# Three attention layers of a decoder on one core: keys spread into head blocks and 17-column values, or queries with zeroed heads, 32-column values and four units scored at once

## The chip, the cores and the metric

The kernel runs on one core of one Trainium2 chip. The time is the device time of one execution in microseconds (us). Before the change it is 3211.93 us, the median of three runs (3211.18 to 3218.74). The core's engines work side by side, each through its own list of instructions, and wait for one another by semaphores: PE (TensorE, matmuls; its weight loads are shown as PEld), DVE (VectorE), ACT (ScalarE), POOL (GpSimd) and SP (which only starts DMAs here).

## The reference

Two decoder layers over 32 sequences of 128 tokens with 256 features, all in float32. Each attention has 16 heads of 16 features. The parts that the change touches:

```
# layer 0, self: groups of 64 queries see their own 64 keys (causal) and 32 cluster keys
w  = softmax(logits of token pairs);  ck, cv = weighted sums of k, v over pairs
qr, kcr, klr = rotary(q), rotary(ck), rotary(k)
p  = softmax(concat([qr @ kcr.T, qr @ klr.T]) / 4, with masked places at -inf)
y  = (p_c @ cv + p_l @ v) @ w_proj.T + b_proj
# layer 0, masked cross attention to ctx (masked places filled with -1e8)
# layer 1, cross attention to ctx without biases
p  = softmax(q @ k.T / 4);  out = (p @ v) @ Wo (+ bo)
```

Between and behind them stand layer norms, a quantised feed forward, a linear self attention with a feed forward, and a mixture of experts. The change doesn't touch those.

## The kernel before

The activations stay on the chip (`st.x`, 32 sequences of 128 rows by 256 columns). Each layer is a phase, and every phase goes through the 32 sequences in 8 groups of G = 4. A group has 16 units; a unit is 4 heads of one sequence, so 4 units make a sequence. Within a group the work is written out by hand in steps `s`: in steps 0 to 15 unit `s` is scored, its row maxima taken, its exponentials computed, turned (transposed through PE) two steps later and multiplied with the values two steps after that. In the steps from 16 on, the next group is prepared (normalised rows transposed, then the projections to q, k and v), while the last units run out. Every engine has the same steps in its own list, and runs through it in order.

- `attention_phase` serves the self attention. Its PE scores one unit at a step (L625 to L637): a bf16 matmul lays the causal mask into the bank (L633), and two matmuls (L634, L636) multiply 64 query rows each with `kbd`, a block of keys in which each head's 16 rows stand in columns of their own and all other places are zero. POOL builds `kbd` from `kT` (L501, 128x1280 elements, two heads' chunks per sequence). DVE takes the row maxima and subtracts them (L894, L897), ACT takes one exponential of the whole unit (L764), PE turns it (L665) and multiplies with the values, `v`, whose 17th column of ones gives the row sum (L679, 17 columns each). DVE divides (L908, L910), PE turns the result (L689), ACT keeps it and PE multiplies with `wo` (L696).
- `context_attention_phase` serves the masked and the cross attention. PE scores two units at once (`scores_pair`, L1168 and L1172) in two row tiles of 64 partitions; `kbd` is 128x512 here (L1035). The maxima stay apart (L1354) and enter the exponential as its bias, so ACT has four per unit, one a head (L1281). POOL adds up halves and quarters of the exponentials (L1058, L1066), DVE sums the rest and inverts it (L1389, L1393), POOL spreads the reciprocals over 16 columns (L1074, `spread_recips`), PE turns them (L1203, `turn_recips`), ACT keeps them (L1272), DVE scales the output (L1378) and PE multiplies with `wo` (L1210, `output_product`). The values are held in 48 columns a pair of heads (head, zeros, head), and 32 of them are used as weights at a time (L1193), so that four heads land in four column tiles.
- PSUM banks go round in rings. `wide` holds scores and projections: three banks in the self attention, four in the others. A unit's bank is free when its exponentials (in the self attention: its subtraction) are done.
- `load_phase` loads x in four DMAs, waits for all of them, then takes the statistics of the 32 sequences (L357, L360, L366 to L370).

## Time and profile before

| | |
|---|---|
| median of three runs | 3211.93 us |
| profiled execution, its own time | 3199.8 us |
| span of that execution | 3198.0 us |
| granted clock of PE over the span | 0.884 |
| PE, DVE, ACT, POOL busy | 2548.5, 1671.9, 1016.3, 1207.8 us |
| self attention, groups of | 68.3 us (scores of the first unit of a group at 282.88, 351.16, 419.43) |
| masked attention, groups of | about 50.3 us (774.27, 824.57, 874.62) |
| cross attention, groups of | about 50.8 us (2271.19, 2323.27, 2373.20) |

A busy time is the union of an engine's instructions, each from its start to its end; neighbours overlap, so an instruction's duration is longer than the distance to the next. For matmuls this distance is what counts. A float32 matmul of the program stands as two records in the trace, a transpose and a bf16 matmul as one. PEclk is the share of 2.4 GHz that PE was granted: 0.5 means the lower level of 1.2 GHz.

### The profile page before, as it was taken

How to read it: one execution, taken by the hardware profiler on the slowest of the kernel's cores; microseconds unless marked ns; L12 is line 12 of the kernel's file. 1: busy time of each engine (PE TensorE's matmuls, PEld its weight loads, DVE VectorE, ACT ScalarE, POOL GpSimd, SP SyncE). 2: the span in 40 equal slices, each digit the busy share in tenths (PEclk: the TensorE clock that was granted, in tenths of full speed). 3: DMA queues.
4: the chain of work that ended last, by engine and by line, in shares of the span. 5: the costliest groups of instructions: out<-in, count | busy, mean ns of one | idle time of the engine just before them, and what ended most of it. 6: DMA issues, size and time to landing. Idle time of an engine off the chain costs nothing. (4 is left out here: it accounts for less than half of the span.)

```text
span 3198.0 us, 50325 instructions
## 1 busy us (share of the span) xinstructions
PE 2548.5 (80%) x15166; PEld 1651.2 (52%) x15167; DVE 1671.9 (52%) x3722; ACT 1016.3 (32%) x2356; POOL 1207.8 (38%) x1393
## 2 busy tenths in 40 slices
PE   3999999788885556889989878868878850499997
PEld 1555555465553333566666656545555540266665
DVE  3666656566666888455555544545555525122222
ACT  0222222345453444233233221215454610122222
POOL 2443344457674223222232211125565604322222
PEclk9999999999997778888788889989999855699999
DMA  3000000100000000100000000000000083222222
GB/s 98 1 0 0 0 0 0 56 15 8 15 7 17 0 0 0 35 0 0 0 0 0 0 14 0 0 8 14 13 7 13 0 279 110 64 46 44 46 45 36
DMA packets 69210, 79.31 MB, mean 25 GB/s; under 512 B 7456, under 2 KB 64032, under 8 KB 69152
## 3 DMA queue, kind: packets, MB, share of 16 engines
q1 hardware_dynamic: 49088, 54.27, 5.6%
q0 software_dynamic: 13296, 17.77, 3.4%
q10 hardware_dynamic: 6768, 6.56, 0.6%
q8 instruction: 30, 0.49, 0.1%
q14 instruction: 28, 0.23, 0.0%
HBM read 47.11 MB, written 31.46 MB: 25 GB/s over the span
## 5 line engine op out<-in xcount | busy, mean ns | idle before, releaser
L2627 POOL DMA_INDIRECT out<-tile_result,tile_home x71 | 110.5, 1556 | 326.1 <-DVE tile_result L2729 321.1
L501 POOL TENSOR_TENSOR self_kbd<-self_kT,weights_even 128x1280 f32<-128x1280 f32 x64 | 184.1, 2895 | 112.0 <-ACT self_kT L745 93.5
L1785 POOL TENSOR_TENSOR perf_f<-perf_f,perf_floor 128x512 f32<-128x512 f32 x128 | 132.9, 1038 | 222.1 <-ACT perf_f L1957 222.1
L1281 ACT ACTIVATE mask_sc<-mask_wide_bank,mask_mx 128x128 f32<-128x128 f32 x512 | 147.7, 435 | 80.6 <-DVE mask_mx L1354 80.3
L2704 DVE TENSOR_TENSOR tile_y<-tile_silu,tile_up_bank 128x512 f32<-128x512 f32 x71 | 48.9, 688 | 230.0 <-PE tile_up_bank L2652 230.0
L1281 ACT ACTIVATE cross_sc<-cross_wide_bank,cross_mx 128x128 f32<-128x128 f32 x512 | 148.0, 416 | 48.1 <-DVE cross_mx L1354 47.2
L1849 PE MATMUL perf_wide_bank<-weights_odd,perf_qk 128*128 128x512 f32 x256 | 158.1, 716 | 3.4 <-DVE perf_f L2018 2.7
L1957 ACT ACTIVATE perf_f<-perf_f 128x512 f32<-128x512 f32 x128 | 80.6, 630 | 231.5 <-DVE perf_f L2018 231.5
L2652 PE MATMUL tile_gate_bank<-moe_w,tile_xT 128*128 x284 | 135.5, 600 | 0.3 <-issue 0.3
L2668 PE MATMUL tile_res_bank<-moe_w,tile_yT 128*128 x568 | 134.2, 379 | 0.0
L2014 DVE TENSOR_REDUCE perf_mx<-perf_wide_bank 128x8 f32<-128x512 f32 x128 | 87.9, 686 | 88.5 <-PE perf_wide_bank L1849 86.9
L2652 PE MATMUL tile_up_bank<-moe_w,tile_xT 128*128 x284 | 134.1, 595 | 0.0
L1354 DVE TENSOR_REDUCE cross_mx<-cross_wide_bank 128x4 f32<-128x512 f32 x128 | 83.6, 685 | 87.9 <-PE cross_wide_bank L1172 85.3
L764 ACT ACTIVATE self_sc<-self_sc 128x384 f32<-128x384 f32 x128 | 66.9, 523 | 195.9 <-DVE self_sc L897 195.9
L1354 DVE TENSOR_REDUCE mask_mx<-mask_wide_bank 128x4 f32<-128x512 f32 x128 | 83.7, 686 | 80.6 <-PE mask_wide_bank L1172 78.0
L2143 PE MATMUL mlp_outs_bank<-weights_even,mlp_hT 128*128 128x256 f32 x512 | 119.5, 397 | 1.0 <-ACT mlp_hT L2167 1.0
L1058 POOL TENSOR_TENSOR cross_folded<-cross_sc 128x256 f32<-128x256 f32 x128 | 92.9, 728 | 62.8 <-ACT cross_sc L1281 60.0
L2643 PE MATMUL tile_xT_bank<-ident,tile_rows 128*128 128x128 f32 x142 | 27.7, 277 | 110.1 <-DMA tile_rows<-slot_x 109.6
L2132 PE MATMUL mlp_hid_bank<-mlp_uT,weights_even 128*128 128x512 f32 x256 | 113.4, 602 | 0.9 <-ACT mlp_uT L2159 0.9
L2143 PEld LDWEIGHTS mlp_outs_bank<-weights_even,mlp_hT 128*128 128x128 f32 x512 | 102.7, 202 | 16.9 <-issue 1.9
L636 PE MATMUL self_wide_bank<-self_kbd,self_qT 128*64 128x384 f32 x256 | 110.0, 512 | 0.0
L2668 PEld LDWEIGHTS tile_res_bank<-moe_w,tile_yT 128*128 128x128 f32 x568 | 102.5, 190 | 11.0
(357 smaller groups left out, 6247.4 us busy)
## 6 DMA issues: line engine op xcount, KB each, us to landing
slot_x<-moe_unused SPq DMA_DIRECT2D x1, 9159.0 KB, 45.7
tile_rows<-slot_x SPq DMA_DIRECT2D x71, 129.0 KB, 2.1
moe_w<-in_moe_w SPq DMA_DIRECT2D x8, 1024.0 KB, 14.4
stream<-in_x SPq DMA_DIRECT2D x4, 1024.0 KB, 14.8
mask_cin<-in_ctx SPq DMA_DIRECT2D x8, 512.0 KB, 3.8
cross_cin<-in_ctx SPq DMA_DIRECT2D x8, 512.0 KB, 3.8
out<-stream ACTq DMA_DIRECT2D x1, 4096.0 KB, 21.6
moe_w<-in_moe_w SPq DMA_DIRECT2D x8, 512.0 KB, 12.3
```

Source lines behind the costliest of these rows:

```text
L501: pool.tensor_tensor(kbd[:, j % KB, :, :], bc(kT[:, c, t, :][:, None, :], [P, KH, KC]), table, ALU.mult).then_inc(ready.sem, 1)
L636: mm = pe.matmul(view[GS:S, :, :], qT[:, c, t * S + GS:(t + 1) * S], keys[:, :, GS:KS], start=False, stop=True, skip_group_check=True)
L1058: pool.tensor_tensor(folded[:, u % 2, :, :], one[:, :, 0:S // 2], one[:, :, S // 2:S], ALU.add).then_inc(fold_ready.sem, 1)
L1281: ex = act.activation(sc[:, u % SL, h, :], wide.bank(u)[:, h * S:(h + 1) * S], ACT.Exp, bias=mx[:, u % SL, h:h + 1])
L1354: dve.tensor_reduce(mx[:, u % SL, :], wide.bank(u)[:, :].rearrange("p (h k) -> p h k", h=UH), AX.X, ALU.max, negate=True).then_inc(mx_read ...
L1785: pool.tensor_tensor(flat, flat, bc(floor[:, :], [P, HH * NF]), ALU.add).then_inc(f_ready.sem, 1)
L1849: pe.matmul(wide.bank(u)[:, :], qk[:, w, c, t * S:(t + 1) * S], omega[:, :], start=True, stop=True).then_inc(wide.filled(u), 1)
L2132: mm = pe.matmul(hid.bank(job)[:, :], w1[:, k, i * P:(i + 1) * P], uT[:, k, :], start=(k == 0), stop=(k == CH - 1))
L2143: mm = pe.matmul(outs.bank(t)[:, 0:D], hT[:, i, t * S:(t + 1) * S], w2[:, i, :], start=(i == 0), stop=(i == IC - 1))
L2627: pool.indirect_dma_start(out, bass.IndirectOffsetOnAxis(home[:, t.slot:t.slot + 1], 0), res[:, t.slot, :], None, compute_op=ALU.add).then ...
L2652: mm = pe.matmul(banks[t.slot][:, :], xT[:, t.slot, k * P:(k + 1) * P], w1[:, bass.ds(e * W1 + (k * 2 * EI + col), EI)], start=(k == 0), s ...
L2668: mm = pe.matmul(res_bank[t.slot][:, 0:D], yT[:, t.slot, k * P:(k + 1) * P], w2[:, bass.ds(e * W2 + k * D, D)], start=(k == 0), stop=(k == ...
```

## The change

`attention_phase` now serves all three attentions, and `context_attention_phase` is gone. Keys are no longer spread: `kT` goes into the matmuls as it is. Instead the queries are held twice, once with the odd and once with the even heads of each 32 partitions set to zero (`qT` has a dimension of 2 more), so that a row tile of 32 partitions, which holds two heads, gives the scores of one of them. The four units of a sequence are the four row tiles, and `scores_four` scores them together, each into its own bank, in matmuls of one head: 128 columns, or 64 and 96 in the self attention. It waits until all four banks of the ring are free. The order of the heads in `wo`, `wv` and the value biases is changed to fit (in `layout`). The self attention takes over from the others: four exponentials a unit with the maximum as bias, folding and spreading of the row sums on POOL, values in 32 columns; its `wide` ring has four banks. POOL multiplies the rotated keys in place once a group (`rotate_keys`). The value bias is no longer added to `v`: its product with `wo` is made once a phase and added to the rows with the output bias (`bvo`). ACT instead of DVE copies the values of the self and masked attention (`keep_values`). `load_phase` takes the statistics of a quarter of x as soon as that quarter is there.

```diff
@@ load_phase
-            dve.wait_ge(x_loaded.sem, 64)
-            for b in range(B):
-                dve.bn_stats(raw[:, b, :], st.x[:, b * D:(b + 1) * D]).then_inc(stats_ready.sem, 1)
...
+            for q in range(PARTS):
+                dve.wait_ge(x_loaded[q].sem, 16)
+                for b in range(q * n, (q + 1) * n):
+                    dve.bn_stats(raw[:, b, :], st.x[:, b * D:(b + 1) * D]).then_inc(stats_ready.sem, 1)
...
@@ attention_phase, POOL
-                pool.tensor_tensor(kbd[:, j % KB, :, :], bc(kT[:, c, t, :][:, None, :], [P, KH, KC]),
-                                   table, ALU.mult).then_inc(ready.sem, 1)
...
+            def rotate_keys(r):
+                if own:
+                    for c in range(CH):
...
+                        pool.tensor_tensor(kT[:, c, :, :], kT[:, c, :, :], bc(rot_k[:, None, :], [P, G, KC]),
+                                           ALU.mult).then_inc(turned_k.sem, 1)
...
+                    if every(s, 8) is not None:
+                        spread_recips(r, every(s, 8))
                     if 0 <= s - 1 < UNITS:
                         fold_halves(r, s - 1)
...
@@ attention_phase, PE
+            def scores_four(r, u):
+
+                t = u // 4
+                four = [(w, wide.bank(w), slice(w % 4 * 2 * HD, (w % 4 + 1) * 2 * HD)) for w in range(u, u + 4)]
+                for w, bank, tile in four:
+                    pe.wait_ge(wide.drained(w), wide.free(r, w))
+                if own:
+                    for w, bank, tile in four:
+                        pe.matmul(bank[:, 0:UH * KU], identb[:, :], causal[:, :, :], start=True, stop=False, skip_group_check=True)
+                if masked:
+                    for w, bank, tile in four:
+                        pe.matmul(bank[:, :], onesb[tile, :], bc(fill[tile, t, :, :], [2 * HD, UH, S]),
+                                  start=True, stop=False, skip_group_check=True)
+                for j in range(UH):
+                    c, e = j // 2, j % 2
+                    for w, bank, tile in four:
+                        if own:
+                            pe.matmul(bank[0:GS, j * KU:j * KU + GS], qT[tile, e, c, t * S:t * S + GS], kT[tile, c, t, 0:GS],
+                                      start=False, stop=True, skip_group_check=True)
+                            mm = pe.matmul(bank[GS:S, j * KU:(j + 1) * KU], qT[tile, e, c, t * S + GS:(t + 1) * S], kT[tile, c, t, GS:KS],
+                                           start=False, stop=True, skip_group_check=True)
+                        else:
+                            mm = pe.matmul(bank[:, j * S:(j + 1) * S], qT[tile, e, c, t * S:(t + 1) * S], kT[tile, c, t, :],
+                                           start=not masked, stop=True, skip_group_check=True)
+                        if j == UH - 1:
+                            mm.then_inc(wide.filled(w), 1)
...
+                        for k in range(CH):
+                            for at, n, first, col in ((0, GS, 0, 0), (S, NC, GS, 0)):
+                                pe.matmul(bank[first:first + n, col:col + D], xT[:, k, t, at:at + n], wv[:, k, :],
+                                          start=(k == 0), stop=(k == CH - 1), skip_group_check=True)
...
@@ attention_phase, ACT
+                        for e in range(2):
+                            done = act.activation(qT[:, e, c, :], wide.bank(job)[:, :], ACT.Identity, scale=qmask[:, e:e + 1],
+                                                  bias=bq[:, 2 * c + e:2 * c + e + 1] if biased else 0.0)
```

Three places show the order. First PE in the masked attention, in the loop over the groups, around steps 8 to 11; `turned` is the bank of the transposes, `out` that of the outputs. Before:

```order
L1168 MATMUL mask_wide_bank<-mask_fill,mask_onesb 128x512 x2
L1172 MATMUL mask_wide_bank<-mask_kbd,mask_qT 128x256 x4
L1182 MATMUL mask_turned_bank<-ident,mask_sc 128x128 x4
L1179 REGISTER_ALU
L1180 REGISTER_ALU
L1182 MATMUL mask_turned_bank<-ident,mask_sc 128x128 x4
L1193 MATMUL mask_out_bank<-mask_pT,mask_v 32x128 x8
```

and after, at the same place:

```order
L668 MATMUL mask_wide_bank<-mask_fill,mask_onesb 128x512 x4
L679 MATMUL mask_wide_bank<-mask_kT,mask_qT 128x128 x16
L688 MATMUL mask_turned_bank<-ident,mask_sc 128x128 x4
L686 REGISTER_ALU
L688 MATMUL mask_turned_bank<-ident,mask_sc 128x128 x4
L701 MATMUL mask_out_bank<-mask_pT,mask_v 32x128 x8
L709 ISA
L711 MATMUL mask_out_bank<-ident,mask_rs_wide 128x128 x2
L688 MATMUL mask_turned_bank<-ident,mask_sc 128x128 x4
```

The scores of the units 8 to 11 stand together ahead of the transposes of the units 5 and 6, and none stand at step 10.

Second, POOL in the same loop, around step 8. Before:

```order
L1058 TENSOR_TENSOR mask_folded<-mask_sc 128x256
L1035 TENSOR_TENSOR mask_kbd<-mask_kT,weights_odd 128x512
L1058 TENSOR_TENSOR mask_folded<-mask_sc 128x256
L1066 TENSOR_TENSOR mask_quarter<-mask_folded 128x256
L1074 TENSOR_TENSOR mask_rs_wide<-mask_rs,mask_one 128x256
```

and after:

```order
L530 TENSOR_TENSOR mask_folded<-mask_sc 128x256
L545 TENSOR_TENSOR mask_rs_wide<-mask_rs,mask_one 128x256
L530 TENSOR_TENSOR mask_folded<-mask_sc 128x256
L538 TENSOR_TENSOR mask_quarter<-mask_folded 128x256
```

The key product is gone, and the spreading of the reciprocals stands ahead of the fold of unit 7.

Third, PE in the self attention, the value projection of one sequence (64 or 32 rows are the partitions written). After:

```order
L642 MATMUL self_wide_bank<-weights_even,self_xT 64x256
L642 MATMUL self_wide_bank<-weights_even,self_xT 32x256
L642 MATMUL self_wide_bank<-weights_even,self_xT 64x256
L642 MATMUL self_wide_bank<-weights_even,self_xT 32x256
L645 MATMUL self_wide_bank<-weights_even,self_xT 64x256 x2
```

Before, the four matmuls of 64 rows stood first and the two of 32 rows behind them.

## Rows read from the trace of the kernel before

**Rows 1.** Stretches: from:to, length, each engine's busy us (count), PEclk, DMA share, GB/s

```profile
351.10:385.80 34.70, 34.22 (x342) 18.47 (x341) 26.80 (x53) 12.20 (x25) 16.58 (x13) 1.00 0.00 0
385.80:419.40 33.60, 30.02 (x170) 17.81 (x169) 15.94 (x40) 4.82 (x10) 12.26 (x6) 0.90 0.00 0
824.50:855.40 30.90, 24.01 (x233) 16.90 (x233) 19.93 (x38) 19.89 (x70) 25.90 (x38) 0.94 0.00 0
855.40:874.60 19.20, 18.03 (x113) 11.69 (x111) 10.79 (x25) 4.61 (x12) 7.25 (x11) 1.00 0.11 31
2271.20:2304.10 32.90, 25.63 (x217) 17.81 (x217) 20.18 (x38) 21.46 (x71) 22.36 (x33) 0.84 0.00 0
```

**Rows 2.** Timeline of PE, a unit of the self attention: start, us, what

```profile
307.53 0.33 PE L633 MATMUL self_wide_bank<-weights_even 128*128 128x384 bf16 x1
...
308.17 0.49 PE L636 MATMUL self_wide_bank<-self_kbd,self_qT 128*64 128x384 f32 x1
308.59 0.64 PE L665 MATMUL self_turned_bank<-ident,self_sc 128*96 128x128 f32 x4
309.16 0.65 PE L679 MATMUL self_out_bank<-self_v,self_pT 96*64 96x17 f32 x16
309.74 0.34 PE L633 MATMUL self_wide_bank<-weights_even 128*128 128x384 bf16 x1
```

**Rows 3.** Timeline, two units of the masked attention

```profile
851.47 0.39 PE L1168 MATMUL mask_wide_bank<-mask_fill,mask_onesb 64*128 64x512 bf16 x2
851.47 0.85 PEld L1172 LDWEIGHTS mask_wide_bank<-mask_kbd,mask_qT 64*128 64x128 f32 x8
851.69 1.03 PE L1172 MATMUL mask_wide_bank<-mask_kbd,mask_qT 64*128 64x256 f32 x8
...
852.45 1.18 ACT L1281 ACTIVATE mask_sc<-mask_wide_bank,mask_mx 128x128 f32<-128x128 f32 x4
...
852.65 1.09 PE L1182 MATMUL mask_turned_bank<-ident,mask_sc 128*128 128x128 f32 x8
852.75 0.69 DVE L1354 TENSOR_REDUCE mask_mx<-mask_wide_bank 128x4 f32<-128x512 f32 x1 [0.62 <-PE mask_wide_bank L1172]
...
853.46 0.43 ACT L1272 COPY mask_rsT<-mask_out_bank 128x256 f32<-128x256 f32 x1
853.71 1.23 ACT L1281 ACTIVATE mask_sc<-mask_wide_bank,mask_mx 128x128 f32<-128x128 f32 x4
...
854.72 0.69 ACT L1296 COPY mask_pT<-mask_turned_bank 128x512 f32<-128x512 f32 x1
...
855.19 1.27 ACT L1281 ACTIVATE mask_sc<-mask_wide_bank,mask_mx 128x128 f32<-128x128 f32 x4
```

**Rows 4.** Timeline of POOL and of PE, the first reciprocals of a masked group

```profile
841.84 0.61 POOL L1074 TENSOR_TENSOR mask_rs_wide<-mask_rs,mask_one 128x256 f32<-128x256 f32 x1
...
842.51 0.44 PE L1203 MATMUL mask_out_bank<-ident,mask_rs_wide 128*128 128x128 f32 x2 [4.53 <-POOL mask_rs_wide L1074]
...
843.28 1.91 PE L1172 MATMUL mask_wide_bank<-mask_kbd,mask_qT 64*128 64x256 f32 x8
```

**Rows 5.** Timeline of ACT, start of a cross group

```profile
2326.03 1.28 ACT L1281 ACT_TABLE_LOAD   x1 [4.39 <-DVE cross_mx L1354]
```

**Rows 6.** Timeline of PE and DVE, preparation of a self group

```profile
324.50 0.75 DVE L821 SCALAR_TENSOR_TENSOR self_qT<-self_wide_bank,weights_even 128x512 f32<-128x512 f32 x1 [0.96 <-PE self_wide_bank L561]
...
329.19 7.06 PE L561 MATMUL self_wide_bank<-self_xT,weights_even 128*128 128x320 f32 x16 [2.78 <-DVE self_xT L839]
...
337.82 11.48 PE L603 MATMUL self_wide_bank<-weights_even,self_xT 128*64 128x256 f32 x48
...
350.22 1.10 PE L696 MATMUL self_tail_bank<-weights_even,self_oT 128*128 128x256 f32 x4 [0.55 <-ACT self_oT L782]
```

**Rows 7.** Timeline of the load phase

```profile
22.90 10.55 DVE L357 BATCH_NORM_STATS2 ld_raw<-stream 128x6 f32<-128x256 f32 x32 [22.90 <-DMA stream<-in_x]
...
36.44 5.47 POOL L370 TENSOR_TENSOR rstd<-ld_var,ld_mhalf 128x32 f32<-128x32 f32 x1
```

More of the change, by code:

```diff
@@ L230, in __init__ @@
         else:
-            self.spread = region.take(UH)
+            self.qmask = region.take(2)
             self.parts = region.take(1)
@@ L1136, in prepare @@
                         transposed(r, ("xT", c), xn, True)
-                    pe.wait_ge(ctx_loaded.sem, ctx_loaded.at(r + 1, 0))
-                    for c in range(CH):
-                        transposed(r, ("cT", c), cin, False)
+                    if not own:
+                        pe.wait_ge(ctx_loaded.sem, ctx_loaded.at(r + 1, 0))
+                        for c in range(CH):
+                            transposed(r, ("cT", c), cin, False)
+                if own and part == 1:
+                    pe.wait_ge(prod_ready.sem, prod_ready.at(r, CH))
+                    pe.wait_ge(wide.drained("logits"), wide.free(r, "logits"))
+                    for k in range(CH):
+                        mm = pe.matmul(wide.bank("logits")[:, 0:G * GS], ones[:, :], prod[:, k, :, :],
+                                       start=(k == 0), stop=(k == CH - 1))
+                    mm.then_inc(wide.filled("logits"), 1)
                 if part == 1:
@@ new lines, in prepare @@
+                if own and part == 2:
+                    act.wait_ge(cl_ready.sem, cl_ready.at(r, 2))
+                    act.activation(expo[:, :, :], expo[:, :, :], ACT.Exp).then_inc(expo_ready.sem, 1)
+                if own and part == 3:
+                    for c in range(CH):
+                        for i in range(2):
+                            drain(r, ("kT", c, i), lambda bank: act.activation(
+                                kT[:, c, 2 * i:2 * i + 2, :], bank[:, 0:2 * KC].rearrange("p (t k) -> p t k", t=2),
+                                ACT.Identity, bias=bk[:, c:c + 1]))
@@ new lines, in prepare @@
+                if not own and part == 1:
+                    for c in range(CH):
+                        job = ("qT", c)
+                        act.wait_ge(wide.filled(job), wide.full(r, job))
+                        for e in range(2):
+                            done = act.activation(qT[:, e, c, :], wide.bank(job)[:, :], ACT.Identity, scale=qmask[:, e:e + 1],
+                                                  bias=bq[:, 2 * c + e:2 * c + e + 1] if biased else 0.0)
+                        done.then_inc(wide.drained(job), 1)
@@ L1268, in keep_recips @@
+                if own and part in (4, 5):
+                    for t in range((part - 4) * 2, (part - 4) * 2 + 2):
+                        keep_values(r, ("v", t), t)
+                if not own and part in (3, 4):
+                    keep_values(r, ("v", part - 3), 2 * (part - 3) + 1)
             def keep_recips(r, t):
@@ L1321, in prepare @@
                         drain(r, ("cT", c), lambda bank: dve.tensor_copy(cT[:, c, :], bank[:, :]))
-                if biased and part == 1:
+                if masked and part == 1:
                     dve.wait_ge(ctx_loaded.sem, ctx_loaded.at(r + 1, 0))
@@ L2786, in tables @@
     heads = np.repeat(np.eye(HH, dtype=np.float32), HD, axis=0)
-    half = np.tile(np.repeat(np.eye(UH, dtype=np.float32), HD, axis=0), (P // ROWS, 1))
+    parity = np.arange(P) // HD % 2
+    qmask = np.stack([parity == 0, parity == 1], axis=1).astype(np.float32)
     local = np.arange(GS)
@@ L2850, in layout @@
     io["mask_bv"], io["mask_bo"] = a["L0_xattn_bv"], a["L0_xattn_bo"]
+    order = np.arange(D).reshape(CH, 2, 2, 2, HD).transpose(1, 0, 3, 2, 4).reshape(-1)
+    for n in ("self", "mask", "cross"):
+        io[f"{n}_wo"], io[f"{n}_wv"] = io[f"{n}_wo"][order], io[f"{n}_wv"][:, order]
+    for n in ("self", "mask"):
+        io[f"{n}_bv"] = chunked(io[f"{n}_bv"][order])
     return io
```

877 lines of the change are left out of this document (237 added, 640 removed).

## The prediction

> **What bounds the kernel now.** I read the busy shares by stretch first, one stretch for the units of a group and one for the preparation of the next, then the timeline of one unit in each attention, then what each engine waited for. The reader is to see this. In the self attention PE is busy for 34.22 of the 34.70 us in which the 16 units run [rows 1]: PE bounds it, at 2.21 us a unit (307.53 to 309.74), of which 1.06 are scores, 0.57 transposes and 0.58 values [rows 2]. The preparation takes 33.60 us, 30.02 of them PE. In the masked attention PE is busy for 24.01 of 30.90 us while the units run, and for 18.03 of 19.20 in the preparation [rows 1]. The hole in its units has one cause. POOL's list holds key products and folds ahead of the first reciprocals, so that these come at 841.84 and PE waits 4.53 us, and then runs at the lower clock: eight score matmuls span 1.91 us instead of 1.03 [rows 3, 4]. The cross attention has the same hole, and a clock of 0.84 while the units run [rows 1]. So PE bounds all three, POOL once a group in two of them, and ACT is next: in the masked units it is busy for 19.89 of 30.90 us.
>
> **Scores.** A float32 record streams its columns twice. At 2.4 GHz, 384 columns are 0.32 us, and 308.17 to 308.59 is that plus 0.1 for the change of tile shape [rows 2]. Two row tiles of 64 run side by side today: eight records of 256 columns span 1.03 us, where one behind another they would take 8 x 0.213 = 1.7, and eight weight loads span 0.85 in all [rows 3]. I take it that four row tiles do the same. Then four units need 8 rounds of 128 columns, 8 x 0.107 = 0.86 us, what two units need today, and the four mask matmuls take what two take. The time from the start of the mask to the first row maximum, 1.28 us (851.47 to 852.75), stays, for four units. In the self attention the four causal matmuls are one row tile of full height, one behind another: 0.32 (what is left of 1.06 for one, with its change of shape) + 3 x 0.16 = 0.8. Eight rounds of 96 columns in 32x64 tiles are 0.64, and 0.2 passes until the result is seen (my estimate from the 1.28 above, less 0.22 and 0.86): 1.64 us for four units instead of 4.24. The unknown is whether the tiles overlap at four. Below, no further overlap leaves the masked scores at 2.4 and the self ones near 4.2, which is about the old price; above, the sum holds.
>
> **The barrier of four banks.** This is what the change adds. `scores_four` waits for the exponentials of the unit before it, and during scores and row maximum ACT has nothing: its list has the next exponentials first, and the copy behind them. PE's list has scores ahead of the transposes of the last three units, so these wait too. A round of four units (a quad) in the masked attention is a closed chain: hand-overs 0.1, scores 1.28, maximum 0.69, then on ACT three exponentials at 1.01 each (852.45 to 853.46), two copies at 0.47 (854.72 to 855.19), the kept reciprocals at 0.25 (853.46 to 853.71), and the last exponentials to their end 1.18 [rows 3]. Sum 7.5 us. PE has 24.01 / 4 = 6.0 us of work in a quad today, less 1.2: it fits. DVE has 19.93 / 4 = 5.0 us and comes late where the rows are added just ahead of a maximum; I give it 0.6 once a group (bounds 0 and four times that). Over a group: first quad (no kept reciprocals, one copy, no wait) 6.7, second 7.2, third 7.5 + 0.6. Of the fourth PE needs 6.6 until the preparation starts: 2.1 to the first exponentials, 2.5 on ACT to the kept reciprocals, 0.43 for these, 0.43 for the scaling (a 128x256 copy), 1.1 for the product with `wo` [rows 3, 6]. Together 28.6 us, against 30.9: -2.3 a group. The gain is the hole of 4.5 us and its slow clock; the units themselves get no shorter, since ACT and the barrier bound them.
>
> For the PSUM side of this the Trainium skill, TensorEngine Tiling (Array Packing), section PSUM Bottleneck, says that tiling speeds up TensorE but not the emptying of PSUM, which may become the bottleneck. The trace agrees, with 1.01 us of exponentials a unit against 0.3 of scores; by the sum of PE's savings alone (1.2 us a quad and the hole) the group would lose 9 us rather than 2.3.
>
> **Key products, doubled queries, values.** POOL loses 4 + 4 key products a group and spreads the reciprocals earlier, so the hole goes; its folds fit into a quad (25.90 us of work a group today, [rows 1]). ACT has two more activations of the queries a group and copies the values; both stand beside projections, PE being busy for 18.03 of 19.20 us. I take the preparation at 19.2 as before (bounds -1 and +1.5). Masked: -2.3 x 8 = -18 us.
>
> **Cross.** The same quads without the mask's 0.22: 28.6 - 0.9 = 27.7, plus the load of ACT's table of 1.28 us, which stands between the first maximum and the first exponentials [rows 5] and stays: 29.0. Before, the groups have 50.8, less 19.1 of preparation, 31.7. -2.7 x 8 = -22 us.
>
> **Self, units.** Hand-over 0.1, scores 1.64, maximum of 384 columns 0.55 (0.69 by columns, rounded up); ACT has four exponentials of 96 columns a unit instead of one of 384. Their price lies between 0.76 (1.01 by columns) and 1.01; I take 0.9, nearer the middle since each has a fixed part. 3 x 0.9 + 2 x 0.47 + 0.25 + 1.05 = 4.9, and a quad 7.2. A group: 6.4 + 6.95 + 7.8, and 6.6 to the preparation: 27.8 against 34.7, -6.9. At 1.01 it would be 1.4 less of a gain. DVE loses the subtraction.
>
> **Self, preparation.** DVE turns each chunk of queries twice, and the chain from there to the keys, for which PE waits 2.78 us, grows by one such step, +0.75 [rows 6]. The value projection: 48 records of 256 columns are 48 x 0.213 = 10.2 us, and the row spans 11.48: about 1.2 us, with the end of the last record, for eight changes between tiles of 64 and of 32 columns, 0.15 each [rows 6]. The new order changes sixteen times: +1.2. At the end PE waits until ACT has copied the last sequence's values in three copies (1.0), kept the reciprocals (0.43) and DVE has scaled (0.43), with hand-overs 2.2, where 0.9 passes today between the end of the projection (337.82 + 11.48) and 350.22: about +1.2 [rows 6]. The smaller values give back 0.3. Together +2.8. Self: (-6.9 + 2.8) x 8 = -33 us. Bound below: if the 64 and 32 column tiles of one step run side by side, 32 of the 48 records pair up partly, 16 records x 0.213 go and the changes with them: -5.3 a group, -42 in all. The only change between such tiles in the trace costs 0.15, so I take the drain. The same page, section Key Properties, says that changing the tiling mode drains the engine; by it the 1.2 stands.
>
> **Load and phase starts.** Today statistics start when all of x is there, 22.90, and end with a power of 128x32 on POOL at 41.91 [rows 7]. Of the last quarter stay 10.55 / 4 + 0.6 + 0.3 + 1.6 = 5.1 of 19.0: -14 (only -4 if all quarters land together). The product of the value bias, ahead of two phases: +3 in all.
>
> **Sum.** -33 - 18 - 22 - 14 + 3 = -84. The profiled execution took 3199.8 us; so 3116. It stands 12.1 below the median of the runs shown, so I expect 3128 as the median.
>
> **Rivals.** (a) The value tiles pair up: 42 less, 3086. For it: different columns of the array. Against: the 0.15 above. (b) The clock. The barrier leaves PE idle for up to 2 us a quad. If it then stood at 1.2 GHz for the scores, each quad of the 96 would pay 0.88 us (1.91 against 1.03, [rows 4]): +84, no change left, 3212. Against it: the waits that preceded a fall here were of 4.5 us. (c) The rate at which PE can take records. A unit of the self attention has 25 records in 2.21 us today, 88 ns each; a quad after has 154 (4 causal, 64 scores, 16 transposes, 64 values, 6 others), a masked one 90. At 88 ns the self quad is 13.6 us instead of 8.7: (13.6 - 8.7) x 32 = +157 instead of -55, masked and cross +0.4 x 64 = +26, and the kernel takes 3366. It decides from 56 ns on (8.7 / 154). Against it: 16 records of values follow in 0.58 us, 36 ns each [rows 2], but they may have been queued. The Trainium skill, TensorE: Matmul & The Clock Gate, section "Wait — 56ns, not 53.3ns?", gives a floor of about 25 ns a matmul, or about 62 where the sequencer's microcode issues them. By 25 nothing changes; by 62 the self quad would be 9.5 us and the self attention no faster. (d) The row tiles' weight loads or streams don't overlap at four: masked scores 2.4, self 4.2, +1.1 x 64 + 2.6 x 32 = +154, 3282. Against it: the eight loads of [rows 3].
>
> **Chances.** Forecast 0.52, (a) 0.20, (b) 0.11, (c) 0.09, (d) 0.06, rest 0.02. The range is 3045 to 3215: (a) with the better half of the unknowns below, (b) above; (c) and (d) lie outside. 0.3% is 10 us, what can be told from no change. Faster: forecast, (a) and a third of (b), and the rest: 0.78. Same: a third of (b), 0.04. Slower: 0.18.
>
> **What would show it.** Self units of a group at 27.8 us, preparation at 36.4; masked units 28.6, cross 29.0. Scores of a masked quad within 1.1 us of PE, starting right behind the end of exponentials; no wait of PE for the spread reciprocals; ACT waiting about 2.1 us for the first maximum of each quad. The load phase's power ends near 28. Wrong if the four score rows of a quad don't start together, if PEclk falls below 0.85 in the units, or if 16 changes of tile in the value projection don't show.

## The result, and the profile after

The changed kernel takes **3189.51 us** (median of 4 runs, 3188.02 to 3190.22), the kernel before on the same chip 3212.19 (3211.18 to 3218.74): a ratio of 0.9925, 95% interval 0.9907 to 0.9942. That is 23 us less. The forecast was 84 less: right sign, size off by a factor of 3.7.

Stages by the first and the last TensorE record of each, in the two profiled executions, and in four kernels of the experiments:

| stage, us | before | after | E3 pairs | E7 prep | E8 before, spread first | E10 |
|---|---|---|---|---|---|---|
| first transposes of self | 45.3 | 33.0 | 33.0 | 32.7 | 44.8 | 32.8 |
| self | 552.5 | 551.9 | 522.9 | 496.2 | 552.3 | 453.7 |
| mask | 409.9 | 409.1 | 386.1 | 406.7 | 380.3 | 361.2 |
| cross | 410.8 | 410.6 | 402.0 | 411.7 | 386.7 | 395.8 |
| performer (untouched) | 566.1 | 576.5 | 576.4 | 587.8 | 577.3 | 594.7 |

So nearly all of the gain stands in the load phase. The three attentions, forecast at -33, -18 and -22, are as long as they were. The untouched performer stage wanders with its clock (0.85 in the profiled run of before, 0.83 after, 0.79 in E12), so I compare edits by the stages they touch, and medians second. The performer stage before, then after:

```profile
1286.10:1852.20 566.10, 501.78 (x2304) 357.88 (x2304) 303.24 (x676) 174.19 (x303) 155.09 (x180) 0.85 0.01 3
```

```profile
1267.60:1844.10 576.50, 512.21 (x2304) 366.22 (x2304) 299.41 (x676) 174.50 (x303) 155.01 (x180) 0.83 0.01 4
```

A stage also differs a little where its code is the same: self is 461.1 us in E9 and 453.7 in E10, and E1, with the attentions of before, has 550.0 for self and 406.5 for mask instead of 552.5 and 409.9. So a few us of one stage in one profiled run are not a difference.

The stretches of after that answer to [rows 1], in the same columns: units and preparation of a self group, of a masked group, and one whole cross group.

```profile
342.07:372.16 30.09, 21.82 (x512) 15.80 (x513) 17.80 (x39) 18.43 (x71) 18.91 (x33) 0.89 0.00 0
372.16:410.01 37.85, 31.43 (x190) 16.73 (x189) 13.30 (x30) 10.34 (x26) 6.22 (x9) 0.91 0.00 0
...
808.80:840.46 31.66, 21.76 (x297) 17.03 (x298) 19.71 (x38) 20.07 (x70) 21.43 (x33) 0.84 0.00 0
840.46:859.78 19.32, 18.03 (x116) 11.71 (x115) 9.44 (x21) 7.18 (x15) 3.98 (x7) 1.00 0.11 31
...
2194.55:2246.20 51.65, 39.72 (x394) 28.76 (x393) 28.07 (x57) 28.16 (x86) 22.57 (x36) 0.87 0.04 10
```

No engine is busy for more than 22 of the 31.66 us of the masked units, and PE's clock is 0.84 there (0.94 before). In the self units PE went from 34.22 busy of 34.70 to 21.82 of 30.09; the preparation went from 33.60 to 37.85.

The timeline of after shows the closed chain: second and fourth quad of a masked group, the rows of PE, DVE and ACT in order of time (start, us, engine, line).

```profile
812.63 0.65 PE L688 MATMUL mask_turned_bank<-ident,mask_sc 128*128 128x128 f32 x4 [2.56 <-ACT mask_sc L828]
816.23 0.62 PE L668 MATMUL mask_wide_bank<-mask_fill,mask_onesb 32*128 32x512 bf16 x4 [2.95 <-ACT mask_sc L828]
816.61 1.95 PE L679 MATMUL mask_wide_bank<-mask_kT,mask_qT 32*128 32x128 f32 x32
```

```profile
818.56 1.29 DVE L934 TENSOR_REDUCE mask_mx<-mask_wide_bank 128x4 f32<-128x512 f32 x2 [5.62 <-PE mask_wide_bank L679]
...
819.28 1.14 ACT L828 ACTIVATE mask_sc<-mask_wide_bank,mask_mx 128x128 f32<-128x128 f32 x4 [3.19 <-DVE mask_mx L934]
...
833.56 0.40 PE L668 MATMUL mask_wide_bank<-mask_fill,mask_onesb 32*128 32x512 bf16 x4 [1.06 <-ACT mask_sc L828]
833.77 1.07 PE L679 MATMUL mask_wide_bank<-mask_kT,mask_qT 32*128 32x128 f32 x32
```

PE waits for exponentials, DVE for PE, ACT for DVE: each row's bracket names the next engine of the ring. At full clock 32 score records span 1.07 us, for four units; eight records of twice the columns span 1.03 for two units in [rows 3]. So four row tiles do work side by side: the records of the fourth quad start in fours, at 833.774, .791, .794 and .798, and the next four from 833.882. Behind waits of 2.56 and 2.95 us the same 32 records span 1.95. The granted clock is 0.50 from 814.41 to 821.24, the lower of the two levels, as in [rows 4].

### The profile page after: what moved, and what is told of

The parts are those of the page before. It is cut to its first block and busy times, and to the rows that moved or that the text cites. A ratio compares the mean times of both kernels' runs of the same rounds, so it can differ in the third digit from the quotient of the medians.

```text
span 3188.2 us, 55858 instructions
## 1 busy us (share of the span) xinstructions
PE 2417.9 (76%) x17726; PEld 1623.4 (51%) x17735; DVE 1559.4 (49%) x3484; ACT 1141.8 (36%) x2872; POOL 1056.7 (33%) x1451
## 5 line engine op out<-in xcount | busy, mean ns | idle before, releaser
L828 ACT ACTIVATE self_sc<-self_wide_bank,self_mx 128x96 f32<-128x96 f32 x512 | 131.8, 367 | 106.6 <-DVE self_mx L934 106.6
L530 POOL TENSOR_TENSOR mask_folded<-mask_sc 128x256 f32<-128x256 f32 x128 | 93.9, 734 | 78.3 <-ACT mask_sc L828 74.0
L934 DVE TENSOR_REDUCE self_mx<-self_wide_bank 128x4 f32<-128x384 f32 x128 | 66.3, 549 | 104.5 <-PE self_wide_bank L676 104.5
L688 PE MATMUL cross_turned_bank<-ident,cross_sc 128*128 128x128 f32 x512 | 83.3, 312 | 35.4 <-ACT cross_sc L828 29.8
## 6 DMA issues: line engine op xcount, KB each, us to landing
slot_x<-moe_unused SPq DMA_DIRECT2D x1, 9159.0 KB, 44.8
```

Source lines behind the costliest of these rows:

```text
L530: pool.tensor_tensor(folded[:, u % 2, :, :], unit[:, :, 0:KU // 2], unit[:, :, KU // 2:KU], ALU.add).then_inc(fold_ready.sem, 1)
L688: mm = pe.transpose(turned.bank(u)[0:KU, h * P:(h + 1) * P], sc[:, u % SL, h, :], ident[:, :])
L828: ex = act.activation(sc[:, u % SL, h, :], wide.bank(u)[:, h * KU:(h + 1) * KU], ACT.Exp, bias=mx[:, u % SL, h:h + 1])
L934: dve.tensor_reduce(mx[:, u % SL, :], wide.bank(u)[:, 0:UH * KU].rearrange("p (h k) -> p h k", h=UH), AX.X, ALU.max, negate=True).then_inc ...
```

## Experiments

Each kernel was timed against the kernel before on the same chip, where before took 3206 to 3212 us; so a distance between the medians of two experiments is good to some 6 us only. Two theories stood against each other for the lost gain: the **barrier** (PE may score only when four banks are free, so scores, maximum and exponentials run one after another), and the **clock** (the waits of the barrier let PE fall to 1.2 GHz, and the slow scores lie on the ring). Apart from these, the self preparation got dearer.

**E1, load phase alone.** The kernel before with the changed `load_phase`.

```
-            dve.wait_ge(x_loaded.sem, 64)
-            for b in range(B): ...
+            for q in range(PARTS):
+                dve.wait_ge(x_loaded[q].sem, 16)
+                for b in range(q * n, (q + 1) * n): ...
```

> The kernel before with the new load phase alone (statistics and powers by quarters of x), nothing of the attentions changed. In the profile after, the first attention starts 14 us sooner, and the three attentions have the length they had. Theory (the load phase gives 14, and the attentions give the other 9 of the measured 23 us): 3198 us, a ratio of 0.9956. Rival (the whole gain of the change is the load phase, the attentions gave nothing): 3189, a ratio of 0.993. Rival (the 14 us are hidden later): no change.

Measured 3193.83, ratio 0.9956 (0.9938 to 0.9975): 14 us by the ratio, 8 to 20 by its interval. The first transposes stand at 32.5 instead of 45.3, 12.8 sooner. In after, POOL's last power runs from 25.38, where [rows 7] had 36.44:

```profile
25.38 1.67 POOL L371 TENSOR_TENSOR rstd<-ld_var,ld_mhalf 128x8 f32<-128x8 f32 x1
```

By the medians 9 us are left for everything else; by the stages the three attentions gave 1.6 together, which can't be told from nothing.

**E8, hole alone.** The kernel before, with POOL's `spread_recips` first in its step:

```
+                    if s >= 8 and (s - 8) % 4 == 0 and (s - 8) // 4 < G:
+                        spread_recips(r, (s - 8) // 4)
                     if s % 2 == 0 and 2 <= s <= 2 * KB:
                         late_keys(r, KB + s // 2 - 1)
```

> The kernel before, with POOL spreading the reciprocals ahead of the key products and folds of the same step, in the masked and cross attention. Theory of the forecast (the hole of 4.5 us a group with its slow clock is what the masked and cross units have to give): the reciprocals come 2 us sooner, -2 to -2.9 x 16, -32 to -46 us, 3170, ratio 0.987. Rival (behind the hole ACT and the barrier of exponentials bound the units, so its removal is taken back): 3210, ratio 1.0.

Measured 3154.68, ratio 0.9831 (0.9793 to 0.9869): 54 us, more than the upper end expected. Two moved lines beat the whole change. The stages agree: mask -29.6, cross -24.1. The wait of 4.53 us of [rows 4] is 0.40 here, and PE doesn't fall behind it; units of a masked group in the columns of [rows 1]:

```profile
824.85 0.44 PE L1203 MATMUL mask_out_bank<-ident,mask_rs_wide 128*128 128x128 f32 x2 [0.40 <-POOL mask_rs_wide L1074]
```

```profile
809.38:837.18 27.80, 24.00 (x233) 16.95 (x233) 20.38 (x38) 20.28 (x70) 25.22 (x37) 0.94 0.00 0
```

So 27.8 us is what two pairs in flight do with the hole mended. The changed kernel mended the same hole and needs 31.7. The changed form costs it 3.9 us in a masked group, and 3.0 in a cross group (24 us of the stage by 8): the gain was made and given back. That this is the four units scored at once, and not another part of the change, is for E3 and E10 to show.

**E3, scores of two units at a time**, in the changed kernel:

```
-                four = [... for w in range(u, u + 4)]
+                four = [... for w in range(u, u + 2)]
...
-                    if s % 4 == 0 and s < UNITS:
+                    if s % 2 == 0 and s < UNITS:
```

> The changed kernel, with the scores of two units at a time instead of four (row tiles of 32 as they are, two side by side, two banks waited for instead of four). PE pays 0.86 us more a quad in the masked and cross units. Barrier theory (the closed chain of a quad, scores, maximum, four exponentials, is what bounds the units): ACT runs on through a group as in the middle of a group before (two units in 2.75 us), masked units 26 to 27 us instead of 31.7, cross the same, self 26 instead of 30.1, sum about -110, 3080 and a ratio of 0.959. Clock theory alone (only the slow scores cost): at most -43, 3147. PE theory (PE is the bound after all, the tiles of four are what helps): slower than 3190 by 0.86 x 96 = 80 us, 3270.

Measured 3143.44, ratio 0.9809 (0.9782 to 0.9835), 46 us less than after by the medians and 37 by the two ratios; by the stages -29, -23 and -9, 61 together (the profiled execution, 3130.36, is the lowest of its four). The PE theory falls: more PE work made it faster. The expected 110 wasn't reached. In the masked attention the reason is the clock, as E10 shows below. First and second half of a masked group's units:

```profile
768.50:783.30 14.80, 12.32 (x117) 10.05 (x116) 7.88 (x14) 9.34 (x32) 8.81 (x14) 0.66 0.00 0
783.50:798.18 14.68, 14.13 (x185) 11.09 (x182) 11.73 (x24) 10.80 (x38) 12.57 (x19) 1.00 0.00 0
```

The first half is at 0.66, behind the group's first wait of 2.09 us, and PE then has work almost without a gap until the clock comes back. In the cross attention groups of 47.11 and 51.88 us take turns, with granted clocks of 0.93 and 0.84 (2264.31 to 2311.42 and on to 2363.30); in the slow one the clock is 0.50 for 17 us. The barrier is a real cost, but not the only one.

**E2, PE kept busy in the waits, too much.**

```
+                pe.wait_ge(wide.drained(u), wide.free(r, u))
+                for _ in range({4: 18, 8: 14, 12: 6}.get(u, 0)):
+                    pe.matmul(wide.bank(u)[:, 0:P], ident[:, :], ident[:, :], ...)
                 for w, bank, tile in four: ... wait for the four banks
```

> The changed kernel, with PE multiplying ident by ident into the first bank of the next quad while it waits for the exponentials: 18, 14 and 6 matmuls of 128 columns ahead of the scores of the second, third and fourth quad of a group. They add no result (the scores overwrite the bank). Clock theory (the wait at the barrier lets PE fall to 1.2 GHz, and the slow scores lie on the chain of each quad): the scores of a masked quad span 1.07 us in every quad instead of 1.95 in two of four, 0.9 us less in two quads of each of 24 groups, -43 us, so 3147 and a ratio of 0.980. Rival (the wait itself is the cost, the clock is nothing): 3190 as now, ratio 0.9925, or up to +10 where a dummy comes late.

Measured 3292.71, ratio 1.0262 (1.0223 to 1.0300): a miss. 18 matmuls are 36 records, and started at the low clock they span 6.64 us in a wait of 2.95. The scores behind them do span 1.06 in every quad, so the first half of the clock theory holds, but nothing follows for its price. The self attention grew by 53 us, more than the late dummies explain: 37 of them are six holes of 5.8 to 6.5 us at the starts of its groups, which E5 has too.

**E5, the same with smaller fills.** 6 matmuls ahead of a group's first transposes, and 9, 7 and 4 ahead of the scores.

> The changed kernel with extra PE work sized to stay inside the waits: 6 matmuls of ident by ident ahead of the first transposes of a group (into the bank that they fill next), and 9, 7 and 4 ahead of the scores of the second, third and fourth quad (into the bank that the scores fill next). They add no result. At 2.4 GHz they are 1.3, 1.9, 1.5 and 0.9 us of PE in waits of 2.56, 2.95, 2.08 and 1.06. Clock theory (the falls to 1.2 GHz that follow the waits lengthen the chain of quads 2 and 3 by 0.9 us each): 48 quads x 0.9 = -43 us, 3147, ratio 0.979, with the masked scores at 1.07 us in every quad. Rival (holding the clock is not possible with holes of 0.6 to 1.3 us left, or each dummy delays as much as it gives): 3190, ratio 0.9925.

Measured 3189.68, ratio 0.9959 (0.9941 to 0.9978): no gain over after. By the stages it is two opposite things. Mask is 394.1 (-15.0) and cross 401.1 (-9.5), as the clock theory has it; self is 574.3 (+22.4). Six of the eight self groups, each turn of PE's loop behind its first, start like this:

```profile
357.93 0.14 PEld L668 LDWEIGHTS self_wide_bank<-weights_even 128*128 128x128 bf16 x2 [6.08 <-issue]
357.96 0.80 PE L668 MATMUL self_wide_bank<-weights_even 128*128 128x384 bf16 x2 [5.71 <-issue]
```

and the page's row of the instruction queue reads, here and in after:

```profile
q8 instruction: 92, 1.51, 0.2%
```

```profile
q8 instruction: 35, 0.57, 0.1%
```

"issue" means that PE waited for nothing the profile shows. Two packets of the instruction queue lie inside this hole of 5.7 us, and about nine start in each turn of the loop; in after none starts between 111 and 546 us. I read this as a loop that, longer by the added matmuls, is loaded anew each turn. The six holes are 35 us together. The other 13 came back; I put them down to the clock, which no run shows apart for the self attention.

**E12, the same fills in masked and cross only.**

> The changed kernel with the extra PE work of the second fill (6, 9, 7 and 4 matmuls of ident by ident in the waits of a group) in the masked and cross attention only; the self attention is the changed kernel's. In the run with the fill everywhere each self group began with 5.7 us in which PE waited for nothing that the profile shows, beside two packets of the instruction queue, and the kernel moved 1.51 MB of instructions instead of 0.57. Theory (the longer loop of the self attention no longer stays on the engine and is loaded anew each turn; the clock gain is there all the same): self back at 552 us, instructions back at 0.57 MB, masked 394 and cross 401 us as with the fill everywhere, 3190 - 24 = 3165, ratio 0.985. Rival (the 5.7 us come from the fill of the group before, or from the clock): self stays above 560, or the masked and cross gain goes away.

Measured 3180.82, ratio 0.9898 (0.9877 to 0.9919). Self 549.7, mask 393.9, cross 401.3, and the instruction queue moved 0.61 MB: theory confirmed, the holes are gone with the length of the loop, and the gain of the other two stages stays. The median is 16 above the forecast of 3165, and its interval overlaps that of after; the performer stage stood at 596.7 us and a clock of 0.79 in the profiled run, 20 us longer than in after's, and the lowest of the six runs is 3164.08. So by the stages the clock costs the changed kernel 15 us in the masked and at least 9 in the cross attention. At least, since one fill of a cross group came late: behind a wait of 2.42 us its 18 records span 3.80 us instead of the 2.17 below. Quads of a masked group start at 798.92, 806.37, 813.76 and 821.47, 7.4 to 7.7 us apart (8.6 and 8.7 in the slow quads of after):

```profile
803.18 2.17 PE L663 MATMUL mask_wide_bank<-ident 128*128 128x128 f32 x18
806.37 0.40 PE L671 MATMUL mask_wide_bank<-mask_fill,mask_onesb 32*128 32x512 bf16 x4 [1.02 <-ACT mask_sc L834]
806.59 1.07 PE L682 MATMUL mask_wide_bank<-mask_kT,mask_qT 32*128 32x128 f32 x32
```

**E4, finished units ahead of the scores.** The lines of `turn` and `values` stand before `scores_four(r, s)` in PE's step instead of behind it; nothing else differs.

> The changed kernel, with the transposes and values of finished units ahead of the next scores on PE's list instead of behind them, four units scored at once as in the change. PE then has 1.1 to 1.7 us of work inside each wait of the barrier. Barrier theory: the chain of a quad is untouched but for its clock, so between nothing and -43 us (3190 to 3147), and ACT still waits for the first maximum of each quad for 2.4 us. Clock theory: nearly all of the 43, 3150, with the scores at 1.07 us in every quad. Rival (the late transposes are what delays ACT's copies and so the exponentials): more than 43 less.

Measured 3256.02, ratio 1.0153 (1.0121 to 1.0186): slower than after by 66 us, against both theories (self +28, mask +12, cross +26). In the last quad of a masked group the previous exponentials end at 868.56 (867.42 + 1.14), and the scores start at 870.32:

```profile
867.42 1.14 ACT L828 ACTIVATE mask_sc<-mask_wide_bank,mask_mx 128x128 f32<-128x128 f32 x4
...
868.77 1.04 PE L688 MATMUL mask_turned_bank<-ident,mask_sc 128*128 128x128 f32 x8
...
869.74 0.65 PE L701 MATMUL mask_out_bank<-mask_pT,mask_v 128*32 128x128 f32 x16
...
870.32 0.40 PE L668 MATMUL mask_wide_bank<-mask_fill,mask_onesb 32*128 32x512 bf16 x4
```

The transposes didn't run inside the wait, as I had assumed. PE had waited 2.02 us for DVE's copy of turned exponentials (until 864.66), and then had transposes, values, the output product (866.95, 1.99 us) and more transposes and values ahead of the scores. So 1.8 us went onto the ring here. With a closed ring, the order on PE is worth as much as the barrier (66 us lost here, 61 gained by E3).

**E6, value projection in the old order**, both 64-row products of a sequence and then the 32-row one.

> The changed kernel with the value projection of the self attention in the order of before: both 64-row products of a sequence first, then the 32-row one (2 changes between tiles a sequence instead of 4). Theory (each change of tile costs 0.15 us): 8 changes fewer a group, -1.2 x 8 = -10 us, 3180, ratio 0.9895, the projection of a group 11.5 us instead of 12.7. Rival (the difference has another cause, for example the wait for the value banks): 3190 and the same span.

Measured 3186.77, ratio 0.9942 (0.9918 to 0.9966); the median can't tell it from after, its performer stage standing at 588. Self is 544.7, -7.2, or 0.9 a group, no more than the spread of a stage. The reading rests on the row: the projection spans 11.7 us from 317.31 instead of 13.1, each with the 0.36 of a block of values inside. The term of the changes of tile (1.2 us a group) was about right.

**E7, three edits of the self preparation**: E6's order; the doubled-query steps of DVE behind the cluster keys; the last reciprocals turned and kept ahead of the value projection.

```
 (DVE, part 1)
-                    for c in range(CH): ... qT[:, e, c, :] ...
 (DVE, end of part 2, behind xc_ready)
+                    for c in range(CH): ... qT[:, e, c, :] ...
 (PE)
+                    if own and s == 21: turn_recips(r, G - 1)
                     if s >= UNITS and more: prepare(r, s - UNITS)
 (ACT)
+                    if own and s == 21: keep_recips(r, G - 1)
```

> The changed kernel with three edits of the self attention's preparation: the value projection in the order of before; the four doubled-query steps of DVE moved behind the cluster keys, so that the keys don't wait for them; the last sequence's reciprocals turned by PE and kept by ACT ahead of the value projection and its copies. Theory (the preparation's added 4.3 us a group are 1.4 for the query steps and what stands before them, 1.2 for the changes of tile, 1.5 for the tail at ACT): the keys start up to 2 us sooner, the projection is 1.2 shorter and the tail 2 shorter, -5 x 8 = -40 us, 3150, ratio 0.980. Rival (the preparation is bound by PE alone, 30 us of 33.6, and the chain moves elsewhere): -10 from the order of the projection only, 3180.

Measured 3151.08, ratio 0.9840 (0.9806 to 0.9874). Self -55.7 us, 6.5 to 7 a group, more than the 40 expected. A self preparation of after, then of E7:

```profile
385.15 7.53 PE L600 MATMUL self_wide_bank<-self_xT,weights_even 128*128 128x320 f32 x16 [1.93 <-DVE self_xT L906]
...
408.93 1.13 PE L718 MATMUL self_out_bank<-weights_even,self_oT 128*128 128x256 f32 x4 [1.91 <-DVE self_oT L951]
410.00 0.81 PE L665 MATMUL self_wide_bank<-weights_even 128*128 128x384 bf16 x4
```

```profile
286.12 4.57 PE L600 MATMUL self_wide_bank<-self_xT,weights_even 128*128 128x320 f32 x16 [3.18 <-DVE self_xT L899]
...
303.49 1.13 PE L715 MATMUL self_out_bank<-weights_even,self_oT 128*128 128x256 f32 x4
305.11 0.81 PE L662 MATMUL self_wide_bank<-weights_even 128*128 128x384 bf16 x4 [0.49 <-ACT self_v L780]
```

The keys come 0.9 us sooner (12.08 us into the group instead of 12.99), their projection spans 4.57 instead of 7.53, the values 1.1 less, the tail from the end of the projection to the first scores 1.6 instead of 3.4. The 3 us of the key projection are the surprise. The granted clock over this row is 0.60 in after and 1.00 in E7, and in before, where the row spans 7.06 [rows 6], it is 0.64. Neither theory had that row.

**E9, pairs and preparation together.**

> The changed kernel with both sets of edits that gained: scores of two units at a time, and the three edits of the self attention's preparation. Theory (barrier and preparation are separate costs, so they add): -61 us of the pairs (in the stages: self 29, masked 23, cross 9) and -56 of the preparation (all self), 3190 - 117 = 3073, or by the medians 3190 - 38 - 38 = 3113; the self groups at 61.5 - 3.6 = 57.9 us. Rival (one lives on the other: with the units of the self attention faster, the preparation's chain is late again): self groups at 60 to 61, 3130.

Measured 3070.65, ratio 0.9580 (0.9524 to 0.9636). The parts add: self 461.1 (groups of 56.2 to 57.6 behind a first one of 62.5), mask 384.7, cross 402.0. The sum by the medians in the expectation has 38 for the pairs, where the medians of after and E3 are 46 apart.

**E10, E9 and a fill of 7 matmuls** ahead of the first transposes of a masked and of a cross group:

```
+                if u == 0 and not own:
+                    for _ in range(7):
+                        pe.matmul(turned.bank(u)[:, 0:P], ident[:, :], ident[:, :], ...)
```

> As the last one, and PE multiplies ident by ident 7 times ahead of the first transposes of each masked and cross group, where it would wait 2.1 us for the first exponentials after four units of scores. Clock theory (in the pairs' masked groups the granted clock of 0.66 in the first half is set off by that wait, and costs 1 to 2 us a group): masked groups all at 46 to 47 us instead of 46.9 and 48.7 in turn, cross 47 instead of 47.1 and 51.9, -8 and -20, 28 less than without. Rival (the clock falls at the wait behind it, for the fourth unit's exponentials, or the first half is bound by ACT anyway): no difference.

Measured 3022.05, ratio 0.9411 (0.9370 to 0.9453), 168 us faster than the changed kernel. Mask 361.2: groups of 44.4 to 44.8, better than expected, and 48 less than after. That is 19 less than E8, so in the masked attention the four units scored at once and the clock account for all that the changed form lost. Cross 395.8, only -6. Behind the fill PE still waits 1.78 us in the cross attention, where ACT's table load of 1.28 us [rows 5] lies, and the clock falls. The first 14 us of a cross group's units, then all units of a masked group:

```profile
2134.00:2148.00 14.00, 11.75 (x111) 9.74 (x114) 7.42 (x14) 9.80 (x32) 8.29 (x13) 0.76 0.00 0
...
731.70:757.46 25.76, 24.06 (x311) 19.33 (x311) 20.23 (x38) 19.88 (x70) 21.30 (x33) 1.00 0.00 0
```

In the slow cross groups of 51.0 us the clock is 0.50 for 13.7 us. This kernel beats both, before and after.

**E11, E10 with DVE's `add_rows` behind the row maximum.**

> As the last one, and DVE adds a sequence's rows and takes their statistics behind the row maximum or the preparation step of that place instead of ahead of it (1.2 us of work). Theory (DVE comes late with a maximum once or twice a group, and ACT waits 1.2 us more for it): -1 to -2 us in each of 24 groups, -24 to -48. Rival (the rows' bank is then free later, and PE waits for it with the values): no gain, or up to +1 a group.

Measured 3026.90, ratio 0.9436 (0.9382 to 0.9491): not told apart from E10. By the stages mask 356.1 (-5) and cross 377.6 (-18), but self 459.2 (+5.5), in one profiled run each. The cross groups of 45.0 and 47.6 us have granted clocks of 1.00 and 0.93, those of 48.1 and 51.0 in E10 0.93 and 0.87: the cross stage follows the clock here too.

## Why the forecast was right or wrong, step by step

- **Load phase, -14: right** (E1: 14 by the ratio, 12.8 by the first transposes; its last power ends at 27.05). **Bias product, +3: small, and smaller than forecast.** It spans 2.0 us in each of two phases, but part of this lies in a wait: against E1 the first transposes come 0.5 us later in self, and 1.2 later behind self's end in mask.
- **Four row tiles overlap: right.** 32 records in 1.07 us. From the start of a self quad to its first maximum 1.79 us (342.07 to 343.86) where 1.64 was forecast. Rivals (c) and (d) fall. The 64 score records of a self quad start within 0.80 us (342.81 to 343.605), two records a matmul, so 25 ns a matmul, where eight tiles of 96 columns side by side would allow less (my estimate: eight rounds of 96 columns at 0.08 us, of which the last would start after 0.56 us). The Trainium skill, TensorE: Matmul & The Clock Gate, section "Wait — 56ns, not 53.3ns?", gives about 25 ns as the least distance of two matmuls however small they are. As a mean the trace agrees, and 62 ns don't hold here; single starts lie closer together, such as the 3 to 17 ns between the four tiles of a round above.
- **The barrier's ring: right as mechanism, short in size.** Forecast quads of a masked group 6.7, 7.2, 8.1 and 6.6; measured 7.4, 8.6, 8.7 and 6.9, together 31.7 instead of 28.6. The step that failed is the dismissal of rival (b): the sum prices the scores of every quad at the upper clock. "The waits that preceded a fall here were of 4.5 us" was one row of before read as if it were a limit, and [rows 6] spoke against it: the key projection there stands behind a wait of 2.78 us, and its granted clock is 0.64. Nor did PE idle for "up to 2 us a quad": it waits 2.56 and 2.95 us within the first quad and 2.08 at the end of the second. Behind these the clock is 0.50 from 814.41 to 821.24 and from 824.65 to 828.06, and the scores of two quads of four are slow. The same page of the Trainium skill, section "A second HAM failure mode: psum-queue depth-cycling", tells of a PE that idles briefly between groups of matmuls while it goes round its PSUM banks, and changes its clock back and forth. The trace agrees, with waits of 2 to 3 us and 0.84 granted in the units, and I had not weighed it. E12 takes the fall away and comes to 29.5 (7.45, 7.4, 7.7 and 6.9). Of the 3.1 missed, 2.2 are the clock. Of the other 0.9, 0.75 stand in the first quad. About half of that is its first maximum, which comes 1.68 us after the start of the mask (1.30 in the second quad, 1.28 forecast): DVE's statistics of the rows and a pause of 0.42 us stand ahead of it. I had that DVE term in the third quad only.
- **"The units themselves get no shorter": this is what the sum hid.** I took the old hole as worth what is left after the new ring, 2.3 us, and never asked what before would do with the hole alone. E8: 27.8 us a group, 54 us in all. The changed form cost those 54 again, mask and cross together. By E12, at least 25 of them are the clock; E3 gives back 32 of mask and cross by pairs, with the clock at 0.66 for half of a masked group. With the clock held as well (E10) mask is 19 below E8, cross still 9 above it.
- **Self units: forecast 27.8, measured 30.1.** Exponentials of 96 columns at 0.9 us a unit were right (344.63 to 347.33 for three, where the copy behind them starts). Quads 6.95, 8.8, 7.9 and 6.5 against 6.4, 6.95, 7.8 and 6.6: 1.85 of the 2.3 missed are the second quad, at the low clock again (0.74 granted from 349.0 to 357.8).
- **Self preparation: forecast +2.8, measured +4.3.** The keys' start +1.4 (forecast +0.75: the logits also come 0.8 later, DVE's and ACT's last work of the units now standing before them), the value projection with a block of values that moved into it +1.7 (of it the order 1.4 by E6's row, 1.2 forecast), the tail +1.5 (forecast +1.2), the keys' projection -0.3. So self gained 4.6 x 8 in the units and lost 4.3 x 8 in the preparation: -2 by these groups and -1 by the stage, instead of -33.
- **Cross: forecast 29.0 a group for the units, measured about 32** (51.65 less 19.2). Its quads are 8.8, 8.4, 8.5 and 6.8 us. In E12 the second and third are 7.3 and 7.6, so the clock is 2.0 us of a group here; the first is 9.4 there, with the late fill. What else lengthens the first quad is not shown.
- **The miss by the stages:** 32 us in self, 17 in mask, 22 in cross. The clock is 15 to 18 of these in mask and 9 to 16 in cross (E12, by the stages and by the quads), and some 15 in self, by the second quad's row alone. The self preparation is another 12.
- **Rival (a)**, value tiles that pair up: not seen. E6, with the 64-row and 32-row products apart, is the shorter one. (The terms of its price, 16 x 0.213 and 16 changes at 0.15, make 5.8 a group and not 5.3; nothing hangs on it.)
- **Signs named in advance.** "Wrong if PEclk falls below 0.85 in the units": it was 0.84 in the masked ones. "ACT waits about 2.1 us for each first maximum": 3.19 in the slow quads, 2.58 in the fourth.
- **What stays open:** why the performer stage's clock differs from run to run; what besides the clock keeps cross above E8 with pairs; what the changed form's other parts (doubled queries, values copied by ACT) cost or gave by themselves, which no run separates; and which of E10 and E11 is faster.

## What to carry to other kernels

When a change takes away a wait among other things, try the wait's removal alone on the old kernel first: here two moved lines were worth 54 us, and the rewrite that came with them spent it. Scoring more units at once made PE's work cheaper and the ring longer; where PE isn't the bound, try more rounds in flight with less in each. After any edit that adds waits to PE, reread each PE row behind a wait for its clock, and price the slow rows on the ring.

## What the runs showed of the hardware

- PE fell to the lower clock behind waits of 2.56 and 2.95 us with 0.65 us of work between them, and behind one of 2.08 us (masked scores 1.95 us instead of 1.07), yet a wait of 3.18 us in E7 was not followed by a fall (the key projection behind it spans 4.57 us, at a granted clock of 1.00), while 1.97 and 1.93 us with a short piece of work between them were (7.53, at 0.60). The length of one wait doesn't tell it.
- Once at the lower clock PE stayed there through nearly unbroken work in E3: from 773.31 to 783.55 it was busy for 9.91 of 10.24 us, and from 2316.13 to 2333.20 for 16.45 of 17.07, both at 0.50.
- A loop of PE that had grown by 26 matmuls cost 5.6 to 6.2 us at each of six turns, beside packets of the instruction queue (92 instead of 35, 1.51 MB instead of 0.57). The same 26 matmuls in the shorter loops of mask and cross (413 PE records in a masked group of after, 702 in a self group) brought no such hole (E12).
